# Products that nobody reads, in five waits of TensorE in a language-model tower

**Profile.** How to read it: one execution, slowest core, us unless ns; L and a number is a source line. 1 busy time by engine, 2 the same in 40 slices (tenths; PEclk the granted TensorE clock), 3 DMA queues, 4 the chain that set the end, 5 groups by cost and what they waited for, 6 DMA issues and landing times.

```text
span 557.0 us, 7979 instructions
## 1 busy us (share of the span) xinstructions
PE 480.9 (86%) x2584; PEld 334.3 (60%) x2584; DVE 340.6 (61%) x708; ACT 256.9 (46%) x473; POOL 72.6 (13%) x86
## 2 busy tenths in 40 slices
PE   4838388999999788999999879999998789995994
PEld 2726155556768674566777765465777655533793
DVE  2385467775565668774665678865665777713424
ACT  1601035666543256666533247666443236683331
POOL 4863000001010040001010220001010310000200
PEclk9977669999999889999999889999999858999899
DMA  7304430400061022300160042200160053000001
GB/s 227 141 1 65 49 52 7 59 2 2 20 102 14 1 67 33 55 1 0 43 89 0 0 88 39 27 1 0 47 85 0 1 95 57 4 2 1 1 0 39
DMA packets 14836, 21.12 MB, mean 38 GB/s; under 512 B 3168, under 2 KB 7136, under 8 KB 14816
## 3 DMA queue, kind: packets, MB, share of 16 engines
q1 hardware_dynamic: 14816, 20.87, 20.8%
HBM read 5.92 MB, written 2.10 MB: 14 GB/s over the span
## 4 chain that ended last, share of the span: by engine, by line
issue 45%; PE 37%; DVE 6%; POOL 5%; DMA 3%; ACT 3%; SPq 1%; DVEq 0%; POOLq 0%
PE bank L1209 9%; PE bank L1200 9%; PE bank L975 4%; PE bank L1021 3%; PE bank L1034 2%; POOL rstd L356 2%; POOL w_l L365 2%; PE bank L956 2%; DVE hot L809 1%; PE bank L1204 1%; POOL h L374 1%; PE bank L1184 1%; DMA q_stack<-qk_l 1%; PE bank L859 1%; PE bank L938 1%
## 5 line engine op out<-in xcount | busy, mean ns | idle before, releaser
L648 DVE TENSOR_REDUCE row_max<-bank 128x1 f32<-128x512 f32 x256 | 164.7, 684 | 75.0 <-PE bank L975 74.9
L476 ACT ACTIVATE probs<-bank 128x512 f32<-128x512 f32 x256 | 136.5, 601 | 81.2 <-PE bank L1021 80.6
L975 PE MATMUL bank<-k_stack,q_stack 80*128 80x512 f32 x256 | 112.2, 454 | 22.7 <-DVE row_max L648 11.0
L1021 PE MATMUL bank<-q_stack,k_stack 98*128 98x512 f32 x256 | 102.8, 436 | 5.2 <-DVE tokT_l L572 4.4
L1021 PEld LDWEIGHTS bank<-q_stack,k_stack 98*128 98x128 f32 x256 | 47.0, 194 | 65.1 <-ACT probs L476 34.8
L975 PEld LDWEIGHTS bank<-k_stack,q_stack 80*128 80x128 f32 x256 | 52.8, 208 | 43.2 <-DVE row_max L648 21.9
L1034 PE MATMUL bank<-probs,v_ext 128*32 128x512 f32 x512 | 69.0, 612 | 0.7 <-ACT probs L476 0.7
L1209 PE MATMUL bank<-w_h,hot 128*128 128x272 f32 x256 | 57.9, 302 | 2.0 <-DVE hot L809 2.0
L356 POOL TENSOR_TENSOR rstd<-var_eps,minus_half 128x2 f32<-128x2 f32 (+1 forms) x12 | 11.3, 942 | 300.5 <-DVE var_eps L599 300.5
L1209 PEld LDWEIGHTS bank<-w_h,hot 128*128 128x128 f32 x256 | 45.4, 200 | 4.0 <-DVE hot L809 1.7
L513 ACT ACTIVATE hot<-probs 128x512 fp32r<-128x512 f32 x32 | 20.2, 631 | 48.5 <-PE bank L1209 48.3
(11 more groups left out here) (173 smaller groups left out, 747.3 us busy)
## 6 DMA issues: line engine op xcount, KB each, us to landing
k_stack<-qk_h SPq DMA_DIRECT2D x32, 128.0 KB, 4.2
q_stack<-qk_h SPq DMA_DIRECT2D x32, 128.0 KB, 5.0
k_stack<-qk_l SPq DMA_DIRECT2D x16, 128.0 KB, 3.8
q_stack<-qk_l SPq DMA_DIRECT2D x16, 128.0 KB, 5.3
out_dram<-h SPq DMA_DIRECT2D x16, 128.0 KB, 1.7
probs<-in_idx_dram SPq DMA_DIRECT2D x5, 256.0 KB, 3.3
probs<-in_wqkvT_dram SPq DMA_DIRECT2D x1, 768.0 KB, 6.7
probs<-in_w2T_dram SPq DMA_DIRECT2D x1, 768.0 KB, 9.0
```

The lines of the kernel that those rows point to most:

```text
L476: act.activation(probs_ring[:, s % PROBS, i, :], bank[scoresT_bank(n)], ACT.Exp, scale=float(HD) ** -0.5).then_inc(S["exped"], 1)
L648: dve.reduce_max(row_max[:, g % 2, at:at + 1], bank[max_bank(n, first)], axis=AX.X)\
L975: pe.matmul(bank[max_bank(n, first)], q_stack[0:80, g % SLOTS, at + P * i:at + P * (i + 1)], k_stack[0:80, g % SLOTS, at:at + T], start=Tr ...
L1021: pe.matmul(bank[scoresT_bank(n)], k_stack[0:STK, g % SLOTS, T * i + P * kb:T * i + P * (kb + 1)], q_stack[0:STK, g % SLOTS, T * i:T * (i ...
```

**Starting point.**

- median of 3 runs: 558.62 us (557.69 to 559.38)
- profiled execution, its own time: 558.71 us
- its span: 557.0 us
- TensorE products: 480.9 us (86% of the span)
- VectorE: 340.6 us (61%)
- ScalarE: 256.9 us (46%)
- GpSimd: 72.6 us (13%)
- mean granted clock of TensorE: 0.93

**Reference program.**

```python
def tok(idx, v, Wk, Wq, Wv):                   # idx (4, 512), 256 kinds of token
    e = one_hot(idx, 256)
    pos = tril(v[clip(t - s, 0)])              # Toeplitz, 512 x 512
    K, Q = (pos @ e) @ Wk.T, e @ Wq.T
    return where(causal, Q @ K.T, 0) @ (e @ Wv.T) + 0.001

def attention(x):                              # 16 heads of 16
    q, k, v = split(x @ qkv_w.T + qkv_b)
    return softmax(q @ k.T / 4) @ v @ out_w.T + out_b

def ffn(x):                                    # 256 -> 1024 -> 256
    # m1, m2: outer products of tokens 1 to 16 of the same sequence, of low rank
    h = gelu(x @ W1.T + scale * (x @ m1.T) + b1)
    return h @ W2.T + scale * (h @ m2.T) + b2

h = tok(x)
h = h + attention(layernorm(h))
h = h + ffn(layernorm(h))
```

**Patch.** A helper `keep_busy(n, count)` issues `count` products of the constant Toeplitz tile with itself (128 x 128 weights, 512 columns) into PSUM bank `n`. It waits for nothing and signals nothing; the bank is not read before a later product starts it afresh. It is called in five places of TensorE's program:

- in the prologue, ahead of the wait for the first normalised tokens (36 products); behind the wait for the first values (32); one behind each of the first 16 score products; two behind each of the next two
- at the end of every looped sequence, ahead of the wait for the low-rank rows (8)
- in the lead of the last sequence, two around each of its 6 score products
- in the last sequence, ahead of the wait for the normalised rows of the feed-forward stage (14)

```diff
...
                     .then_inc(S["max_turned"], 1)
 
+            def keep_busy(n, count):
+
+                for _ in range(count):
+                    pe.matmul(bank[n], toep[0][:, 0:P], toep[0][:, :], start=True, stop=True)
+
+            keep_busy(5, 36)
             pe.wait_ge(split_l, ND + 3)
             turn_tok(first)
             first("tokT_h", ND)
...
             for n in (2, 3):
                 qk_product(n)
             first("v_made", NT)
+            keep_busy(7, 32)
             for n in range(MG):
                 scores_for_max(0, 0, n, True)
+                keep_busy(7, 1)
             turn_max(first, 0)
             first("max_l", 1)
             for n in range(MG, EARLY):
                 scores_for_max(0, 0, n)
+                keep_busy(7, 2)
...
                 else:
                     wait("qk_l", 4)
-                    more_scores(LEAD - EARLY)
+                    for _ in range(LEAD - EARLY):
+                        keep_busy(0, 2)
+                        more_scores(1)
+                    keep_busy(0, 2)
...
                     for half in range(2):
                         value_products(half)
 
+                else:
+                    keep_busy(3, 14)
+
 
                 wait("h_normed", 1)
                 wait("resid", NT)
...
                 wait("sum_added", NT)
                 if more:
                     scores_for_max(b, 1, MG + 1)
+                    keep_busy(0, 8)
                 wait("low2_l", 1)
```

**Effect.** About level: a run takes 0.38% less time than it did.

| | before | changed |
|---|---|---|
| median of 15 runs | 558.67 us | 556.19 us |
| lowest, highest | 556.68, 560.7 | 554.67, 559.61 |
| ratio of times, 95% interval | | 0.9962 (0.9945 to 0.998) |
| profiled execution, its own time | 558.71 us | 559.05 us |
| mean granted clock in it | 0.93 | 0.963 |

The change makes the kernel about 2.1 us faster (1.1 to 3.1), a fifth of the 10 us that were forecast. The profiled execution is one of the two slowest of its 15 (both above 559 us, at a mean clock of 0.963 and 0.962, where the other 13 had 0.968 to 0.972), so the two traces together show no gain; they are read for where time went between two points. Here are the two lines of the changed kernel's page on its 40 slices. The low digits of the clock have not gone: some have moved.

What follows compares the result with a forecast made beforehand. The prediction took TensorE's clock, halved after waits, as the bound where the change acts. Prologue 2, sequence ends 3.6, last lead 3 and last normalisation 1.5 us made together 10 us: likeliest 548.6 us, range 544.5 to 554.0.

Steps and rivals of the forecast that it cites:

- the premise of the sum: All filled places: gains of prologue, sequence ends, last lead and last normalisation were added up, together 10 us.
- the gain is the slow work behind each wait: Behind filled waits: 512-wide products hold TensorE 0.63 us instead of 0.39, each costing about 0.2 us too much.
- strongest way to a slower kernel: Clock falls despite fillers; at 0.43 us each they overrun prologue and sequence-end waits: about 564 us; slower by over 0.3%: 0.06.
- Prologue: From first projections through the first scores' maxima: earlier projections and faster later work, less 1.5 us given back; net 2 us.
- the first projections lead to the maxima 2.4 us earlier: Prologue: the first two projections, 12 products, lead through the stacks' transfers to the maxima, about 2.4 us earlier.
- the work behind the maxima gains about 1: Prologue, after the maxima of the first scores: the work there gains about 1 us.
- the fillers beside the scores give 1.5 back: Prologue scores: clock falls in some 5 us uncovered; score plus filler is slower than VectorE's 0.6 us: 1.5 us lost.
- Sequence ends: Behind three sequence ends: low clock spoils about nine products, 1.8 us; evictions return a third: 1.2 us each, 3.6 us.
- Last lead: Last sequence: its start hangs on a transfer and stays; two attention steps behind reach full clock, about 3 us less.
- Last normalisation: Behind the 4.34 us wait: transposes and eight products 2.4 us too slow; low-rank chain keeps some: 1.5 us gained.

**Why the prediction was right in direction and wrong in size.**

The forecast was 548.6 us, from 544.5 to 554.0; measured were 556.19 us, a ratio of 0.9962 (0.9945 to 0.998).

**Main cause.** The fillers did raise the clock in most of the waits they fill, but the clock then fell in places that they do not fill. Ahead of each looped sequence's first transposed scores (the first products of its attention loop) TensorE has a wait of 1.46 us. The kernel before has it too, with full clock behind it in its trace. In the changed kernel the granted clock fell from 1.00 (2.4 GHz) to 0.50 (1.2 GHz) within 2 us behind that wait, in the first and the second sequence, in the first steps of attention, where TensorE has no slack: from the first transposed scores to the second weighing of the values it took 10.2 us instead of 7.5, twice. Six more fillers in that wait, added to the changed kernel, brought both stretches back to 1.00 and the time to 551.62 us: 7.5 us faster than the kernel before instead of 2.1. The same six alone in the kernel before changed nothing (ratio 0.9993, 0.997 to 1.0017). Together that shows that about 5.4 us of the gain (3.4 to 7.4, estimated from the two intervals) were lost behind this wait.

**The step that failed** is the premise of the sum, that the places are independent and that a filled wait's gain is kept: "the gain is the slow work behind each wait" counted falls of the clock only where the kernel before has them. That a wait without fillers, harmless before, could get a fall of its own was not priced. The forecast's strongest way to a slower kernel was another one, fillers that overrun their waits; at the sequence's end they end 0.1 us ahead of the low-rank products (203.46 and 203.54). A smaller part of the miss is terms that were too large: with the lead wait filled the whole change gained 7.5 us and its prologue 1.5, so the other three places together gave about 6.0 us (an estimate, 3.9 to 8.1 by the two intervals), where the forecast had 8.1 for them and 2 for the prologue.

In what follows, lag is how far a point of the changed kernel's trace lies behind the same point in the trace of the kernel before.

**Prologue, forecast 2 us faster.** Its fillers alone made the kernel 4.3 us slower (2.3 to 6.3), so the sign was wrong. With the six fillers in the lead wait added, the same prologue was 1.5 us faster than the kernel before (0.3 to 2.7). The forecast had three pieces: the first projections lead to the maxima 2.4 us earlier, the work behind the maxima gains about 1, and the fillers beside the scores give 1.5 back. Three kernels with these fillers (the prologue's alone, the same with six in the lead wait, the changed kernel with six in the lead wait) ran the first projections at full clock in their profiles, and from the turning of the normalised tokens to the fourth score product they took 23.9 us against 25.9 before: 2.0 us earlier. In the changed kernel's own profile most of these products ran at 0.50, and it took 25.0. The wait in front of the fourth score product shrank from 7.88 us to 3.4 to 3.9 (forecast some 5), and the clock fell to 0.50 there, as forecast; a score with its filler then took 0.85 us where VectorE needs 0.6. From the fourth score product to the first looped sequence these four traces take 12.8 to 13.0 us, against 11.0 before, and 11.0 in the changed kernel without the 20 fillers beside the scores: 1.8 to 2.0 us given back. From there to the first transposed scores the three win 0.5 to 0.7. So up to that point the prologue won some 0.75 us, and not 2. Without those 20 fillers the whole kernel took 553.72 us, 2.9 us better than the changed kernel (0.8 to 5.0); what of it goes beyond their own 1.9 is open, as the falls differ too.

**Sequence ends, forecast 1.2 us each.** The local gain fits: between the second weighing of one sequence and the first transposed scores of the next, the changed kernel won 2.2, 1.4 and 0.8 us back (its lag went from 5.3 to 3.1, from 5.8 to 4.4 and from 4.4 to 3.6). But single traces scatter here: with the prologue's and the six lead fillers alone, and none at the sequence ends, the first of these stretches was 1.5 us shorter than before (95.11 to 209.04). A fall of the kernel before at 189 to 193 us, at which no filler stands, was absent in the changed kernel and back (188 to 192 us) with six more fillers in the lead wait. The fall behind the second sequence's lead wait cost 2.7 us.

**Last lead, forecast 3 us.** The two slow attention steps became fast: the lag went from 3.6 us at the first scores to 0.8 at the first weighing. But 1.9 us were given back by the third weighing (lag 2.7): TensorE came early to a stack that was not loaded yet, a new wait of 1.61 us for a transfer, and the clock was low for a stretch behind it. That term was mis-sized: in all four traces with these fillers 14.0 us lie between the first scores and the third weighing, 14.9 before, so 0.9 us stayed instead of 3.

**Last normalisation, forecast 1.5 us.** Right: lag 2.6 at the turning, 0.8 at the low-rank products, 1.8 us won.

**The clock.** The Trainium skill, page "TensorE: Matmul & The Clock Gate", section "Part 1: The HAM clock gate", says that the slow clock is the default and that activity releases it. The traces agree in the main: the slow stretches here followed waits and ended in dense work; but behind the 1.46 us waits they began 1.3 to 2.0 us after the wait was over, with TensorE busy. Its section "Wait — 56ns, not 53.3ns?" gives 426.7 and 215.7 ns between starts of 512-column products at the two clocks. In the changed kernel starts lie 430 ns apart at 0.50 and 230 at 1.00 (45.63, 46.06 and 48.50, 48.73 us), so the slow figure agrees and the fast one is a little longer here.

**What stays open.** Why the kernel before keeps the full clock behind the same 1.46 us wait is not explained, nor what decides where a fall comes. Three looped sequences in each of five profiles with this wait unfilled make 15 such waits: none of the three in the kernel before had a fall behind it, and seven of the other twelve had one (two in the changed kernel, two with the prologue's fillers alone, two without the fillers beside the scores, one without the prologue's). In the three profiles with the wait filled none of nine had. With the prologue's fillers alone the second sequence runs the same program as in the kernel before, and yet it had the fall: what stands near the wait does not decide it alone. A profile shows one execution, and the times of one kernel differ by several us: with the prologue's fillers alone from 558.67 to 566.66.

**What to carry to other kernels.**

Work that only keeps TensorE's clock up can't be judged wait by wait: list all the waits ahead of dense work, the short ones as well, for a fall may come behind one that was harmless before (1.46 us here). After such a change compare the granted clock by stretch, not only its mean: it rose from 0.93 to 0.963 and the time fell by 0.4% only, since two new stretches of low clock (6.8 us each) lie where TensorE has no slack. And a filler pays only in a wait that stays longer than it; beside products that another engine paces (0.6 us per maximum here) it is slower than that engine once the clock is low (0.85 us a pair; some 1.9 us over the prologue's scores).

**What was not expected of the hardware.**

- A short wait can be followed by half the clock: 1.46 us of idle time behind products that ran at 1.00, and 1 to 2 us after it products of 0.63 us instead of 0.40, for most of two attention steps.
- A wait that is filled completely does not protect what follows the next one: in the changed kernel the sequence's end ran at 1.00 from 200 to 212 us, and the clock was 0.74 on average from 212 to 225 us, behind the unfilled wait of 1.46 us.
